# A spectral filter on one core: smoothed bin table, one energy product, smaller row blocks, earlier expansions and a deeper store queue

**Profiler page.** How to read it: one execution, slowest core, us unless ns; L and a number is a source line. 1 busy time by engine, 2 the same in 40 slices (tenths; PEclk the granted TensorE clock), 3 DMA queues, 4 the chain that set the end, 5 groups by cost and what they waited for, 6 DMA issues and landing times.

```text
span 1497.8 us, 30506 instructions
## 1 busy us (share of the span) xinstructions
PE 1304.4 (87%) x13320; PEld 824.8 (55%) x13320; DVE 891.9 (60%) x1477; ACT 368.7 (25%) x897; POOL 0.2 (0%) x4
## 2 busy tenths in 40 slices
PE   7898889888888988889988898888989888899865
PEld 3655647465464655646456474654746556464552
DVE  0465665756647575665656647476575656657566
ACT  2322223222132222222222232222222222222200
POOL 0000000000000000000000000000000000000000
PEclk9999999999999999999999999999999999999986
DMA  9879999999999999999999999999999999998938
GB/s 364 335 260 388 347 399 386 350 380 341 382 368 386 387 340 385 368 391 384 340 386 343 386 397 350 390 344 387 362 383 384 343 384 357 392 380 330 396 140 330
DMA packets 144596, 540.81 MB, mean 361 GB/s; under 512 B 12752, under 2 KB 13136, under 8 KB 144336
## 3 DMA queue, kind: packets, MB, share of 16 engines
q1 hardware_dynamic: 144464, 538.86, 93.4%
HBM read 270.38 MB, written 268.44 MB: 360 GB/s over the span
## 4 chain that ended last, share of the span: by engine, by line
PE 41%; DMA 38%; DVE 12%; ACT 4%; SPq 3%; issue 2%; DVEq 0%
DMA out<-x_slots 20%; DMA x_slots<-in_x 17%; PE ps L428 12%; DVE x_slots L664 7%; PE ps L377 7%; PE ps L410 4%; PE ps L526 4%; PE ps L394 3%; PE ps L388 2%; PE ps L472 2%; PE ps L481 2%; PE ps L492 2%; ACT spectrum L624 2%; SPq L323 2%; SPq L329 1%
## 5 line engine op out<-in xcount | busy, mean ns | idle before, releaser
L664 DVE TENSOR_TENSOR x_slots<-ps,x_slots 128x1024 f32<-128x1024 f32 x512 | 602.9, 1219 | 316.2 <-PE ps L428 316.2
L377 PE MATMUL ps<-x_slots,w_in_sb 128*32 128x256 f32 x4096 | 274.1, 385 | 100.7 <-DMA x_slots<-in_x 74.6
L428 PE MATMUL ps<-room,w_out_sb 32*128 32x512 f32 x2048 | 297.9, 651 | 31.1 <-DVE x_slots L664 29.0
L394 PE MATMUL ps<-mats_sb 128*128 128x256 bf16 x2168 | 282.6, 273 | 4.4 <-DMA mats_sb<-in_mats 4.4
L394 PEld LDWEIGHTS ps<-mats_sb 128*128 128x128 bf16 x2168 | 206.0, 98 | 49.4 <-issue 18.9
L377 PEld LDWEIGHTS ps<-x_slots,w_in_sb 128*32 128x32 f32 x4096 | 112.0, 109 | 204.3 <-DMA x_slots<-in_x 90.6
L556 ACT COPY projected<-ps 128x256 f32<-128x256 f32 x256 | 95.3, 372 | 507.5 <-PE ps L377 507.5
L428 PEld LDWEIGHTS ps<-room,w_out_sb 32*128 32x128 f32 x2048 | 82.8, 185 | 131.6 <-issue 113.2
L410 PE MATMUL ps<-mats_sb,spectrum 128*128 128x128 f32 x1024 | 139.6, 282 | 14.0 <-ACT spectrum L624 14.0
L410 PEld LDWEIGHTS ps<-mats_sb,spectrum 128*128 128x128 f32 x1024 | 124.6, 193 | 47.8 <-issue 29.3
L388 PEld LDWEIGHTS ps<-mats_sb,projected 128*128 128x128 f32 x512 | 51.4, 140 | 176.3 <-ACT projected L556 164.9
(11 more groups left out here) (55 smaller groups left out, 661.6 us busy)
## 6 DMA issues: line engine op xcount, KB each, us to landing
x_slots<-in_x SPq DMA_DIRECT2D x256, 1024.0 KB, 12.5
out<-x_slots SPq DMA_DIRECT2D x512, 512.0 KB, 9.9
bin_counts_sb<-in_bin_counts SPq DMA_DIRECT2D x1, 1139.2 KB, 18.8
mats_sb<-in_mats SPq DMA_DIRECT2D x1, 482.0 KB, 3.6
w_out_sb<-in_w_out_t SPq DMA_DIRECT2D x8, 16.0 KB, 11.8
theta_sb<-in_theta SPq DMA_DIRECT2D x1, 65.0 KB, 10.6
reach_sb<-in_reach SPq DMA_DIRECT2D x1, 65.0 KB, 11.6
w_in_sb<-in_w_in_t SPq DMA_DIRECT2D x1, 16.0 KB, 3.3
```

The lines of the kernel that those rows point to most:

```text
L377: mm = nc.tensor.matmul(pj[BAND * j:BAND * j + BAND, :], w_in_sb[:, k, :], xs[:, b.slot(t), k, 2 * W * rows:2 * W * rows + 2 * W], start=( ...
L394: nc.tensor.matmul(ps[:, bank, 0:C], idle[:, 0:P], idle, start=True, stop=True, skip_group_check=True)
L428: mm = nc.tensor.matmul(expanded[n % 3][:, i, :], w_out_sb[rows, e, P * k:P * k + P], y_sb[block % 2][rows, :], start=True, stop=True, til ...
L664: nc.vector.tensor_tensor(rows, expanded[n % 3], rows, ALU.add).then_inc(added, 1)
```

**Starting point.**

| What | Before |
|---|---|
| time, median of 3 runs | 1501.23 us |
| the profiled execution, time | 1499.55 us |
| the profiled execution, span | 1497.8 us |
| TensorE products busy | 1304.4 us (87%) |
| VectorE busy | 891.9 us (60%) |
| ScalarE busy | 368.7 us (25%) |
| DMA, bytes and mean rate | 540.81 MB, 361 GB/s |
| queue of loads and stores, share of 16 engines | 93.4% |
| chain that ended last | PE 41%, DMA 38%, DVE 12%, ACT 4% |

**Task.**

```python
# x (16, 256, 128, 128) f32, w_in (16, 256), w_out (256, 16)
x_proj = einsum('mc,bchw->bmhw', w_in, x)
fs = fftshift(fft2(x_proj, norm='ortho'))
weighted = (abs(fs).mean(axis=1) * high_mask).reshape(B, -1)
energy = segment_sum(weighted, bin_idx, 180)        # per image, by angle
ep = pad(energy, ((0, 0), (1, 1)))
es = 0.25 * ep[:, :-2] + 0.5 * ep[:, 1:-1] + 0.25 * ep[:, 2:]
# the two highest peaks of es give two angles, these a gain per frequency (1, 1.2 or 0.8)
x_enh = ifft2(ifftshift(fs * gain[:, None]), norm='ortho').real
return x + einsum('cm,bmhw->bchw', w_out, x_enh)
```

**Change tried.** The bin table now holds the smoothing: weight 2 in a magnitude's own bin and 1 in each neighbour, over 182 columns with the wrapped ends, so one product sums the bands and spreads the energies where four shifted ones did. Row blocks are 16 rows instead of 32, with four buffers of half the size instead of two; each expansion is made of products of 256 columns instead of 512, in two halves, with the turn of the new tile between them. The expansions of one batch end at step 12 instead of 15: steps 9 to 11 have two each. Fillers ahead of the projections are set anew. The queue takes 8 stores ahead of the eighth load instead of 6, and 3 ahead of each further load instead of 2.

```diff
-WARM_BEFORE = {10: 8, 11: 12, 12: 14, 13: 16, 14: 18, 15: 18}
+WARM_BEFORE = {8: 16, 12: 4, 13: 4, 14: 4, 15: 4}
+EXPANDS = [(s,) for s in range(9)] + [(9, 10), (11, 12), (13, 14), (15,), (), (), (), ()]
-BLOCKS = 4
+BLOCKS = 8
-CHUNK = 4
-ROWS_AT = {0: (1, 0), 1: (1, 1), 4: (2, 0), 5: (2, 1), 8: (3, 0), 9: (3, 1)}
+CHUNK = 2
+ROWS_AT = {BLOCK_TILES * (block - 1): block for block in range(1, BLOCKS)}
-FIRST_STORES = 6
+FIRST_STORES = 8
+STORES_PER_LOAD = 3
...
-        energy = pc[:, 0:NBINS]
+        energy = pc[:, 0:NBINS + 2]
-        y_sb = [room[:, 512 * s:512 * s + 512] for s in range(2)]
+        y_sb = [room[:, 256 * s:256 * s + 256] for s in range(4)]
...
-                        due = min(FIRST_STORES + NK * (t - SPARE), NEEDED)
+                        due = min(FIRST_STORES + STORES_PER_LOAD * (t - SPARE), NEEDED)
...
-            def expand(b, s):
-                block = ORDER[2 * s][0] // BLOCK_TILES
-                pe.wait_ge(y_copied, b.at(BLOCKS, block + 1))
-                if s > 0:
-                    pe.wait_ge(added, b.at(PAIRS, 2 * s - 1))
+            def expand(b, s, half):
+                block = s // BLOCK_TILES
+                if half == 0:
+                    pe.wait_ge(y_copied, b.at(BLOCKS, block + 1))
+                    if s > 0:
+                        pe.wait_ge(added, b.at(PAIRS, 2 * s - 1))
                 for n in (2 * s, 2 * s + 1):
                     t, k = ORDER[n]
-                    for i in range(2):
-                        chunk = 2 * (t % BLOCK_TILES) + i
+                    for bank in range(2):
+                        chunk = BANDS * (t % BLOCK_TILES) + 2 * bank + half
...
-                        mm = nc.tensor.matmul(expanded[n % 3][:, i, :], w_out_sb[rows, e, P * k:P * k + P],
-                                              y_sb[block % 2][rows, :], start=True, stop=True,
-                                              tile_position=(BAND * g, 0), skip_group_check=True)
-                    mm.then_inc(ex_ready, 1)
+                        mm = nc.tensor.matmul(expanded[n % 3][:, bank, columns],
+                                              w_out_sb[rows, e, P * k:P * k + P], y_sb[block % 4][rows, :],
+                                              start=True, stop=True, tile_position=(BAND * g, 0),
+                                              skip_group_check=True)
+                    if half == 1:
+                        mm.then_inc(ex_ready, 1)
...
                 for s in range(TILES + 1 if new else TILES):
-                    if old and s < TILES:
-                        expand(old, s)
+                    pairs = EXPANDS[s] if old else ()
+                    if pairs:
+                        expand(old, pairs[0], 0)
                     if old and new and ahead <= s - 1:
                         turn_tile(new, s - 1)
-                    if old and s in ROWS_AT:
-                        filter_rows(old, *ROWS_AT[s])
+                    for e in pairs:
+                        if e != pairs[0]:
+                            expand(old, e, 0)
+                        expand(old, e, 1)
+                        if e in ROWS_AT:
+                            filter_rows(old, ROWS_AT[e])
                     if new and ahead <= s < TILES:
                         if old and s in WARM_BEFORE:
-                            if old:
-                                pe.wait_ge(y_copied, old.at(BLOCKS, BLOCKS))
-                            keep_warm(WARM_BEFORE[s])
+                            pe.wait_ge(xt_written, new.at(TILES, s))
+                            keep_warm(WARM_BEFORE[s], 6)
                         project(new, s)
...
-                everywhere = matrix["gather"].to_broadcast([P, P])
-                for n, shift in enumerate((0, 0, 1, -1)):
-                    to = slice(max(shift, 0), NBINS + min(shift, 0))
-                    of = slice(max(-shift, 0), NBINS + min(-shift, 0))
-                    mm = nc.tensor.matmul(es_ps[:, to], everywhere, energy[:, of],
-                                          start=(n == 0), stop=(n == 3), skip_group_check=True)
-                mm.then_inc(bcast_ready, 1)
+                nc.tensor.matmul(es_ps, matrix["gather"].to_broadcast([P, P]), energy,
+                                 start=True, stop=True).then_inc(bcast_ready, 1)
...
-                note(nc.vector.tensor_copy(es[:, 0:1], es_ps[:, NBINS - 1:NBINS]))
-                note(nc.vector.tensor_copy(es[:, 181:182], es_ps[:, 0:1]))
+                note(nc.vector.tensor_copy(es[:, 0:182:181], es_ps[:, 0:182:181]))
```

More of the change, by code:

```diff
@@ L97, in column_tiers @@
         reached = reached[reached >= 0]
-        lo, hi = (0, NBINS) if first == 0 else (int(reached.min()), int(reached.max()) + 1)
+        lo, hi = (0, NBINS) if first == 0 else (int(reached.min()) - 1, int(reached.max()) + 2)
         tiers.append((first, end, lo, hi))
@@ L105, in bin_table @@
     bins = spectrum_tables()[1]
+    half = NBINS // 2
+    above = np.where(bins < 0, -1, np.where(bins == half - 1, -1, (bins + 1) % NBINS))
+    below = np.where(bins < 0, -1, np.where(bins == half, -1, (bins - 1) % NBINS))
     parts = []
     for first, end, lo, hi in column_tiers():
-        counts = sum((bins[:, s, first:end, None] == np.arange(lo, hi)).astype(np.int64) for s in range(2))
-        parts.append(counts.reshape(H, -1))
-    return np.array([0x00, 0x38, 0x40], np.uint8)[np.concatenate(parts, axis=1)]
+        numbers = np.arange(lo, hi)
+        shares = sum(weight * (of[:, s, first:end, None] == numbers).astype(np.int64)
+                     for s in range(2) for weight, of in ((2, bins), (1, above), (1, below)))
+        parts.append(shares.reshape(H, -1))
+    return np.array([0x00, 0x38, 0x40, 0x44, 0x48], np.uint8)[np.concatenate(parts, axis=1)]
 def row_order():
-    h = np.arange(H // 2).reshape(BLOCKS // 2, 2, BANDS, CHUNK)
-    return h.transpose(0, 3, 2, 1).reshape(-1)
+    h = np.arange(H // 2).reshape(BLOCKS // 2, BANDS, 2, CHUNK)
+    return h.transpose(0, 3, 1, 2).reshape(-1)
 def transform_tables():
@@ L238, in spectral_filter @@
         tr = ps[:, 6, 2 * W:4 * W].rearrange("p (r n) -> p r n", r=2)
-        yp = ps[:, 7, :].rearrange("p (i n) -> p i n", i=CHUNK)
+        yp = ps[:, 7, 0:CHUNK * W].rearrange("p (i n) -> p i n", i=CHUNK)
         half = [ps[:, 2 * g:2 * g + 2, 0:GW] for g in range(GROUPS)]
@@ L247, in spectral_filter @@
         e_bands = ps[:, 2, 0:NBINS]
-        es_ps = ps[:, 1, 0:NBINS]
+        es_ps = ps[:, 1, 0:NBINS + 2]
         mats_in = sem("mats_in")
@@ L395, in keep_warm, with filter_rows @@
                                      skip_group_check=True)
[L397 to L403, removed]
+            def filter_rows(b, block):
+                if block == 0:
+                    pe.wait_ge(v_copied, b.at(GROUPS, GROUPS))
+                else:
+                    pe.wait_ge(y_copied, b.at(BLOCKS, block))
                 late = block >= BLOCKS // 2
                 half_block = BLOCKS - 1 - block if late else block
-                for i in range(CHUNK // 2 * part, CHUNK // 2 * part + CHUNK // 2):
+                for i in range(CHUNK):
                     rows = CHUNK - 1 - i if late else i
@@ L411, in filter_rows @@
                                               start=(sine == 0), stop=(sine == 1), skip_group_check=True)
-                if part == 1:
-                    mm.then_inc(y_ready, 1)
-            def expand(b, s):
-                block = ORDER[2 * s][0] // BLOCK_TILES
-                pe.wait_ge(y_copied, b.at(BLOCKS, block + 1))
-                if s > 0:
-                    pe.wait_ge(added, b.at(PAIRS, 2 * s - 1))
+                mm.then_inc(y_ready, 1)
+            def expand(b, s, half):
[4 more added lines that the diff above has]
+                        pe.wait_ge(added, b.at(PAIRS, 2 * s - 1))
                 for n in (2 * s, 2 * s + 1):
                     t, k = ORDER[n]
-                    for i in range(2):
-                        chunk = 2 * (t % BLOCK_TILES) + i
+                    for bank in range(2):
+                        chunk = BANDS * (t % BLOCK_TILES) + 2 * bank + half
                         stands = 2 * BANDS - 1 - chunk if block >= BLOCKS // 2 else chunk
-                        g, e = stands % BANDS, stands // BANDS
+                        g, e = divmod(stands, 2)
                         rows = slice(BAND * g, BAND * g + BAND)
-                        mm = nc.tensor.matmul(expanded[n % 3][:, i, :], w_out_sb[rows, e, P * k:P * k + P],
-                                              y_sb[block % 2][rows, :], start=True, stop=True,
-                                              tile_position=(BAND * g, 0), skip_group_check=True)
-                    mm.then_inc(ex_ready, 1)
+                        columns = slice(CHUNK * W * half, CHUNK * W * half + CHUNK * W)
+                        mm = nc.tensor.matmul(expanded[n % 3][:, bank, columns],
[4 more added lines that the diff above has]
```

(36 more changed lines are left out.)

**Effect.** Run time went up by 1.0%.

The changed kernel took 1516.26 us (median of 10 runs, 1512.47 to 1519.88) against 1500.6 us before (10 runs, 1496.02 to 1505.57). The ratio is 1.0103, with a 95% interval of 1.0087 to 1.0119: slower by one per cent.

What follows compares the result with a forecast made beforehand. The prediction took the DMA queues to bound most of each batch; 1.1 + 1.0 + 0.25 + 2.5 gave about 4.8 us a batch, over fifteen batches 72 us, so 1430 us, range 1402 to 1468 us.

Steps and rivals of the forecast that it cites:

- What bounds the kernel: Whole batch: DMA queues bound most of it, 82.4 us of transfers at 410 GB/s in batches 90.6 us apart.
- this hole: Just ahead of a batch's first stores: most of the 8.2 us of unused DMA time, closed by a shorter load-to-store stretch.
- The short way from transform to first expansion: Before the first expansion: one energy product saves 1.1 us, the halved first row block 1.0 and its copy 0.25.
- The late steps: Last three projection steps: fewer fillers and expansions moved earlier, worth up to 6 us on TensorE, 2.5 us a batch kept.
- The halves: Expansions cut into twice as many products: perhaps 0.2 us each, a cost of 3 us a batch.
- The deeper queue: Store queue: more work stays queued when a load waits for its slot, so DMA should follow the shorter path; no size.
- The clock: Ahead of the transforms: fewer fillers lower TensorE's clock, adding 8 to 9 us a batch, near 1550 us; slower 0.08.

**Why the prediction was wrong.**

The main cause of the slowdown is the new order of the expansions with its fillers, on top of the halved expansions. With order, fillers and store queue put back, and the halved row blocks and the single energy product kept, the kernel took 1486.0 us, 1.1% less than before; with the queue alone put back it took 1518.4 us. So 32 us hang on the order and its fillers as long as the halves are in, and none on the queue. (The fillers were put back with the order, since they belong to it, and some row blocks are filtered a step or more earlier there.) The version that is faster has more fillers in the stream, 86 products a batch against 32, so it is not their number that makes the changed kernel slow.

- **What bounds the kernel.** The prediction took the DMA for the bound, with 8.2 us of a batch unused, and wanted the first store to come sooner after the last load, so that the DMA would fill this hole. That was half right for the kernel before, where TensorE waited 74.6 us for loads. In the changed kernel that wait is 5.8 us and the DMA has 1% of the chain, yet a batch takes 92.5 us instead of 90.9: the engines' own chain had become longer than the DMA's. The last load of a batch lands about as early as before, but TensorE reaches the transform 7.5 us after it instead of 3.7, and the first store 38.4 us after it instead of 36.5: the hole grew.
- **The short way from transform to first expansion.** The prediction gave 2.35 us a batch for the single product and the halved first block. Measured: from the transform to the first expansion 30.4 us became 28.4, so 2.0. This step was right.
- **The late steps: the step that failed.** The prediction said that fewer fillers and no expansions in the last steps were worth up to 6 us on TensorE, and kept 2.5 us a batch of it after the price of the halves (3 us) and of earlier steps with two expansions each. So the doubled steps, and the limit that the last load sets, were left half a microsecond together, and no row was given for it. Instead the stream, from the first expansion of a batch to its successor's transform, grew from 60.4 to 64.0 us. Read in one batch each, the changed kernel against the version of 1486.0 us: from the projection of step 8 to that of step 11 it takes 17.8 us against 11.5, and from there to the last projection 13.2 against 18.3. The late steps give back 5.1 us, much as forecast, but the three doubled steps cost 6.3 us, and 16 fillers moved ahead of step 8 lie on the chain with 1.75 us.

  The 6.3 us are three pauses of 1.4 us, three expansions of 1.15 us that came from the late steps, and one row block of 1.1 us, less 2.4 us of fillers that the other version has there. In the pause nothing of TensorE's is placed beside VectorE's add; in two of the three steps a row block is at hand, but comes only behind the second expansion. Over the run the wait for adds went from 29.0 us to 128.2. Filling the pauses would not have brought the old length back: three doubled steps hold twelve adds of 1.22 us, so VectorE alone needs some 14.6 us for them, an estimate from these figures, and with undivided blocks and the queue of before they took 15.0 us. And without an expansion, the late steps (3.02 us) are bound by the row of fillers, projection, copy, turn and copy; TensorE stands idle in them too.
- **The halves.** The prediction gave them 3 us a batch. With blocks and expansions undivided the changed kernel's stream was 2.5 us shorter and its first expansion 1.0 us later, and it took 1506.3 us. The size was about right, but only beside the new order. With the store queue of before, the stream in the profiled executions takes 60.4 us with neither order nor halves, 61.4 with the halves alone, 60.0 with order and fillers alone, and 64.0 with both. Undivided, the new order (1507.4 us) does not lengthen the stream, but gains nothing either: the projections of the next two tiles then wait 1.9 us a batch for loads, and the mean granted clock is 0.966. Two halves in a row cost no more than undivided products (1.15 us against 1.14), but with the turn between them they take 0.64 and 0.66 us, and the add starts later by the turn.
- **The deeper queue.** The prediction counted on it to let the DMA follow. In the changed kernel it neither helps nor harms (1518.4 us without it). In the kernel before it costs 70 us by itself (1572.2 us), since it puts more stores ahead of the loads that TensorE waits for: the twelfth load of a batch landed 14.0 us after its issue instead of 8.9, and the waits for loads went from 74.6 to 105.1 us over the run. With the queue and without the order the changed kernel took 1531.0 us, with 90.1 us of waits for loads. Only with the new order did the deeper queue cost nothing, and both together (1516.3 us) are worse than neither (1486.0).
- **The clock.** The strongest way to a slower kernel was said to be a lower clock. That was not it: the mean granted clock is 0.991, against 0.988 before. It fell only in other versions, as in the one without fillers in the stream (0.936).

Still open: fillers, order and the place of the row blocks were not told apart with the store queue of before; a row block between the two expansions of a doubled step was not run; and the cause of the shorter last batch (4.6 us) was not sought.

**What to carry to other kernels.**

Before work is moved from a late stage to an early one, look at what it hides there and what will hide its own waits at the new place: a step that pairs TensorE's product with VectorE's add needs other TensorE work beside the add, or the add goes onto the chain. Then add up each engine's time in the new step from the rows at hand: that an add takes 1.22 us stood on the page before, so the 14.6 us of twelve adds in three steps could be worked out beforehand. Where the chain shows a DMA wait, ask how long the engines' chain alone is; if it is about as long, removing the wait brings the other chain to light, not the gain. A deeper store queue puts more stores ahead of each load; here that cost 70 us in one order and nothing in another, so its depth is to be chosen together with the order in which loads are needed and stores become ready.

**What the runs showed of the hardware.**

Fillers on the critical chain were worth their time here. Without those in the stream the granted clock stood at 0.50, 1.2 GHz, for the end of the stream and the first part of the transform, after late steps in which TensorE had been busy for 2 of 4 us; the kernel took 1530.4 us instead of 1516.3, although some 4.2 us of fillers a batch (1.75 and four times 0.61) had left the chain. The Trainium skill says that activity releases TensorE's throttle and idleness brings it back ("TensorE: Matmul & The Clock Gate", "Part 1: The HAM clock gate"); the mean clock of 0.936 without the fillers, against 0.991 with them, agrees.
